# Router of a mixture-of-experts layer: its intermediate tiles in a PSUM bank instead of SBUF

## The chip, the cores and the metric

The kernel runs as one program on the 8 cores of one Trainium2 chip, without any exchange between them. Each core computes half of the 512 positions of one of 4 sequences. The metric is the device time in microseconds of the slowest core.

## The reference, cut to what matters

Four residual blocks follow one another: a state-space mixer, a ternary feed-forward layer, cross-attention, and a mixture of 8 experts with a router over 12 outputs. The change touches the router of the last one alone, where `x` is the normed input:

```python
logits = einsum('bsh,eh->bse', x, classifier_w)       # 12 per position
probs  = softmax(logits)
biased = probs + e_score_correction_bias
_, idx = top_k(biased, 2)
rw     = take_along_axis(probs, idx) * 1.5
w_full = sum(one_hot(idx, 12) * rw[..., None], axis=-2)
act    = silu(x @ gate_w[e]) * (x @ up_w[e])           # 8 experts, 256 wide
out    = sum over e of w_full[..., e] * (act @ down_w[e])
out    = out + x * sum(w_full[..., 8:])                # the 4 outputs without an expert
```

Everything is fp32 in and out. The kernel runs each large product as three fp32r products of high and low halves (`PASSES`), so each weight is split by two passes: ScalarE writes the rounded half, and GpSimd or VectorE subtracts it from the raw weight to give the low half.

## The kernel before

A core holds its 256 positions as two tiles of 128 (`TT` = 2). The program is written out engine by engine: each engine has one list of instructions in a fixed order, and semaphores join them. Nothing reorders them, so the order on each engine is that of the code.

The expert stage, on each engine:

- **PE** runs, for expert e = 0 to 7, `expert_up(e)` (48 matmuls of 256 columns, L1643, into banks 4 to 7) and then `expert_down(e-1)` (12 matmuls of 512 columns, helper `product`, L356, into banks 0 and 1 for even e, 2 and 3 for odd e). After `expert_up(0)` it computes the router's logits (L1668) and, between the two halves of `expert_up(1)`, turns them (`logits_turned`, L1675) into bank 2. `expert_down(e)` waits for `e_alo`, the low half of expert e's activations, and for e = 1 also for two of the router's links (`e_route`), as bank 2 is free by then.
- **ACT** makes the high halves of the weights (`expert_hi`, L849), `e_sil` (L917), the high half of the activations (`e_hs`, L923), and one router instruction, the exponential (L932).
- **POOL** makes the low halves of the gate and up weights (`expert_lo`, L582, 128x2048), and for expert 2 that of the down weight too (`split_down`, L394, 128x1024).
- **DVE** runs, for each expert, `expert_h` (L1271: product with the up half), `expert_alo` (L1276: low half of the activations, `e_hs <- e_h, e_hs`), the low half of expert e+2's down weight (L394), and `expert_add` (L1333) of the expert before. Between `expert_alo(0)` and `expert_h(1)` it runs the whole router.

The router on DVE is a chain of 21 `link`s. Each one is an instruction on 128x24 elements (two tiles of 12 outputs) or a reduction of them to 128x2; each increments `e_route` and the next waits for that, since it reads what the last wrote. In order: maximum and subtraction of the logits, (the exponential on ACT), sum, reciprocal, `probs` (L1302), `biased` (L1303); twice over: maximum, equality, times rank, maximum, pick (L1307 to L1311), with the first pick pushed out of the way between the two rounds (L1315); then the sum of the picks, times `probs`, scaling (L1321), and the sum over the last four (L1322). After it come two instructions on `x` (L1326), one for each tile. The values lie in 13 SBUF tiles `rt[i]` and 8 tiles `r1[i]`.

The helper that makes a link:

```python
def link(i):
    done[0] += 1
    i.then_inc(e_route, 1)
    dve.wait_ge(e_route, done[0])
```

Of the kernel before, what the change touches and what calls it, by code (L numbers as in the profile page):

```python
# [16 lines left out]
P = 128  # L17
# [32 lines left out]
ROUTE_SCALE = 1.5  # L50
FAR = 1e30
# [100 lines left out]
def build(nc, small_in, x_own, x_gate, ctxT_in, in_wT, dtT, ffn_w, down_s, value_w, attn_w, expert_w, out):  # L152
# [99 lines left out]
    rt = [sb(f"route{i}", [P, TT, TOTAL]) for i in range(13)]  # L252
    r1 = [sb(f"route_one{i}", [P, TT]) for i in range(8)]
# [50 lines left out]
    fn, cn, en = (Norm(sem, t) for t in ("fn", "cn", "en"))  # L304

# [91 lines left out]
    with nc.Block() as block:  # L397
# [223 lines left out]
        def _(act):  # L621
# [303 lines left out]
            for e in range(NE):  # L925
                expert_act(e)
                if e == 0:
                    act.wait_ge(e_lgT, 1)
                    nc.scalar.activation(lg_rows[:, :], bank[2][0:TOTAL, 0:T], ACT.Copy).then_inc(e_lgrow, 1)
                    expert_hi(2)  # L930
                    act.wait_ge(e_route, 2)
                    nc.scalar.activation(rt[1][:, :, :], rt[0][:, :, :], ACT.Exp).then_inc(e_exp, 1)  # L932
# [4 lines left out]
        def _(dve):  # L937
# [359 lines left out]
            link(nc.vector.reduce_max(r1[0][:, :], lg, AX_X))  # L1297
            link(nc.vector.tensor_tensor(rt[0][:, :, :], lg, over(r1[0]), ALU.subtract))
            dve.wait_ge(e_exp, 1)
            link(nc.vector.reduce_sum(r1[1][:, :], rt[1][:, :, :], AX_X))  # L1300
            link(nc.vector.reciprocal(r1[2][:, :], r1[1][:, :]))
            link(nc.vector.tensor_tensor(rt[2][:, :, :], rt[1][:, :, :], over(r1[2]), ALU.mult))  # L1302
            link(nc.vector.tensor_tensor(rt[3][:, :, :], rt[2][:, :, :], row(part("eb")), ALU.add))  # L1303
            biased, chosen = rt[3], []
            for c in range(2):
                top, same, key, key_max, pick = r1[3 + 2 * c], rt[4 + 4 * c], rt[5 + 4 * c], r1[4 + 2 * c], rt[6 + 4 * c]
                link(nc.vector.reduce_max(top[:, :], biased[:, :, :], AX_X))  # L1307
                link(nc.vector.tensor_tensor(same[:, :, :], biased[:, :, :], over(top), ALU.is_equal))
                link(nc.vector.tensor_tensor(key[:, :, :], same[:, :, :], row(rank[:, :]), ALU.mult))
                link(nc.vector.reduce_max(key_max[:, :], key[:, :, :], AX_X))  # L1310
                link(nc.vector.tensor_tensor(pick[:, :, :], row(rank[:, :]), over(key_max), ALU.is_equal))  # L1311
                chosen.append(pick)
                if c == 0:
                    rest = rt[7]
# [419 lines left out]
```

## Time and profile before

| | us |
|---|---|
| median of 3 runs (455.97 to 459.95) | 459.09 |
| the profiled execution's own time | 461.14 |
| its span, slowest core (1) | 459.3 |
| spans of cores 0 to 7 | 458.2, 459.3, 454.8, 454.9, 452.2, 450.1, 455.4, 457.0 |
| granted TensorE clock, cores 0 to 7 | 0.916, 0.923, 0.930, 0.926, 0.943, 0.947, 0.923, 0.926 |
| busy PE, DVE, ACT, POOL | 384.9, 339.2, 256.0, 281.5 |
| expert stage on core 1, from its first matmul to the end of the span | 371.1 to 459.3 |

A row of a timeline gives the start in us from the span's start, the length in us, the engine, the line of the kernel, the operation, what it writes and reads by the names of the program (`bank` is a PSUM bank, `route` and `route_one` are the router's SBUF tiles), the shape, the number of instructions that it merges, and, in brackets, how long the engine sat idle before it and what ended that. An instruction's length counts from when the engine took it up, so time in which it stood still inside the engine is part of its length. PEclk is the granted clock of TensorE, 1.00 being 2.4 GHz and 0.50 being 1.2 GHz.

### The profile page before, as it was taken

Reading aid. Unit: us, or ns where it says so; the run is one execution under the profiler, and the core shown is the slowest. Engines: PE = TensorE matmul, PEld = TensorE weight load, DVE = VectorE, ACT = ScalarE, POOL = GpSimd, SP = SyncE. Lnnn points to the kernel's source line nnn. Section 1 sums busy time; section 2 is a strip of 40 time slices with the busy share of each in tenths; the row PEclk is TensorE's granted clock in tenths of the full one; section 3 lists DMA queues with packets and bytes.
Section 4 is the critical chain, followed back from the end, with each engine's and each line's share of the span. In section 5 each row is a group of like instructions: output and inputs, shape, how many; then the busy total and the mean of one; then the engine's idle time right before and its main releaser. Section 6 shows DMA issues by size and latency. Waiting matters only on the chain.

```text
span 459.3 us, 6264 instructions; the slowest of 8 cores (450.1 to 459.3 us)
## 1 busy us (share of the span) xinstructions
PE 384.9 (84%) x2236; PEld 317.0 (69%) x2236; DVE 339.2 (74%) x498; ACT 256.0 (56%) x398; POOL 281.5 (61%) x175
## 2 busy tenths in 40 slices
PE   5775687777777978989898988989898889499997
PEld 1323555545525967968798887989787679499995
DVE  1889999999986535777677878777787566955353
ACT  3446477777761535463767568666757547143510
POOL 1565899998913468955565766786772346445440
PEclk9897799999976998999899999989999989888888
DMA  8929300000005264421345123221310012333301
GB/s 207 324 103 300 95 0 1 1 0 1 0 1 194 79 176 147 137 70 30 120 151 202 51 69 94 69 68 49 120 65 0 2 30 109 138 137 137 139 1 46
DMA packets 9103, 42.08 MB, mean 92 GB/s; under 512 B 976, under 2 KB 1104, under 8 KB 7408
## 3 DMA queue, kind: packets, MB, share of 16 engines
q1 hardware_dynamic: 9072, 41.68, 28.1%
q8 instruction: 18, 0.29, 0.3%
q14 instruction: 13, 0.11, 0.1%
HBM read 41.12 MB, written 0.56 MB: 91 GB/s over the span
## 4 chain that ended last, share of the span: by engine, by line
DVE 35%; PE 35%; issue 12%; ACT 8%; POOL 5%; DMA 4%; SPq 1%; DVEq 0%; ACTq 0%; POOLq 0%
PE bank L356 13%; PE bank L1643 8%; DVE state L1038 8%; DMA f_raw<-ffn_w 4%; PE bank L1453 4%; DVE c_kms L1091 2%; DVE y L1026 2%; DVE c_max L1163 2%; DVE c_pT L1105 2%; DVE c_kss L1087 2%; POOL f_w L498 2%; PE bank L1502 2%; PE bank L1559 2%; DVE c_nmax L1168 2%; ACT f_w L634 2%
## 5 line engine op out<-in xcount | busy, mean ns | idle before, releaser
L536 POOL TENSOR_TENSOR drive<-du,Brow 128x1024 f32<-128x1024 f32 (+1 forms) x34 | 75.8, 2266 | 3.4 <-DVE state L1038 1.7
L1038 DVE TENSOR_TENSOR_SCAN state<-bank,drive 128x512 f32<-128x512 f32 x64 | 72.8, 1191 | 0.0
L582 POOL TENSOR_TENSOR e_w<-e_raw,e_w 128x2048 fp32r<-128x2048 f32 (+1 forms) x9 | 40.9, 4540 | 34.7 <-ACT e_w L849 34.7
L713 ACT ACTIVATE bank<-delta,aneg 128x512 f32<-128x512 f32 x64 | 44.1, 692 | 20.9 <-DVE state L1038 19.3
L1643 PE MATMUL bank<-e_xT,e_w 128*128 128x256 f32 x384 | 51.8, 299 | 0.0
L1643 PEld LDWEIGHTS bank<-e_xT,e_w 128*128 128x128 f32 x384 | 51.2, 211 | 0.7
L384 POOL TENSOR_TENSOR c_w<-c_raw,c_w 128x1024 fp32r<-128x1024 f32 (+1 forms) x24 | 48.6, 2027 | 0.0
L577 POOL TENSOR_SCALAR c_p<-c_p,c_rsum 128x512 f32<-128x512 f32 x32 | 22.7, 723 | 31.7 <-DVE c_rsum L1175 31.7
L1453 PE MATMUL bank<-f_xT,f_w 128*128 128x256 f32 x264 | 35.3, 293 | 6.2 <-POOL f_w L498 6.2
L1453 PEld LDWEIGHTS bank<-f_xT,f_w 128*128 128x128 f32 x264 | 33.7, 197 | 9.1 <-POOL f_w L498 8.2
L1423 PE MATMUL bank<-ident,state 128*128 128x128 f32 x128 | 24.3, 295 | 17.3 <-DVE state L1038 17.3
L1423 PEld LDWEIGHTS bank<-ident,state 128*128 128x128 f32 x128 | 14.7, 144 | 33.9 <-DVE state L1038 27.9
L498 POOL TENSOR_TENSOR f_w<-f_raw,f_w 128x512 fp32r<-128x512 f32 x11 | 21.9, 1995 | 25.6 <-ACT f_w L634 25.6
L830 ACT ACTIVATE c_p<-bank,c_nmax,c_rq 128x512 f32<-128x512 f32 x32 | 24.7, 777 | 19.9 <-DVE c_nmax L1168 19.9
L356 PE MATMUL bank<-e_w,e_hs 128*128 128x512 f32 x96 | 27.5, 446 | 6.3 <-DVE e_hs L1276 6.3
L849 ACT ACTIVATE e_w<-e_raw 128x3072 fp32r<-128x3072 f32 (+1 forms) x10 | 22.6, 2256 | 10.3 <-PE bank L356 9.2
L356 PEld LDWEIGHTS bank<-e_w,e_hs 128*128 128x128 f32 x96 | 20.9, 225 | 10.6 <-DVE e_hs L1276 6.5
L1394 PE MATMUL bank<-v_w_first,ctxT 128*128 128x256 f32 x96 | 24.8, 405 | 3.8 <-ACT c_vraw L704 3.8
L356 PE MATMUL bank<-c_pT,c_vhi 128*128 128x256 f32 x120 | 23.8, 297 | 2.0 <-DVE c_pT L1105 2.0
L356 PE MATMUL bank<-c_w,c_ctx 128*128 128x256 f32 x192 | 25.4, 282 | 0.0
L1528 PE MATMUL bank<-c_xT,c_w 128*128 128x256 f32 x192 | 25.2, 286 | 0.0
L356 PE MATMUL bank<-c_k,c_q 128*128 128x512 f32 x96 | 24.9, 394 | 0.2 <-DVE c_q L1105 0.2
(187 smaller groups left out, 914.4 us busy)
## 6 DMA issues: line engine op xcount, KB each, us to landing
e_raw<-expert_w SPq DMA_DIRECT2D x8, 1536.0 KB, 8.2
f_raw<-ffn_w SPq DMA_DIRECT2D x11, 768.0 KB, 5.1
c_raw<-attn_w SPq DMA_DIRECT2D x16, 512.0 KB, 3.9
Brow<-B_rows SPq DMA_DIRECT2D x4, 1024.0 KB, 10.3
c_raw<-attn_w SPq DMA_DIRECT2D x8, 256.0 KB, 3.2
v_w_first<-value_w SPq DMA_DIRECT2D x1, 1536.0 KB, 16.2
state<-x_gate SPq DMA_DIRECT2D x1, 1024.0 KB, 11.0
ctxT<-ctxT SPq DMA_DIRECT2D x2, 256.0 KB, 3.8
```

The costliest lines, as they stand in the source:

```text
L356: i = nc.tensor.matmul(o, a, m, start=(n == 0), stop=(n == len(steps) - 1))
L384: eng.tensor_tensor(c_w[:, p % 2, 1, at:to], c_raw[:, at:to], c_w[:, p % 2, 0, at:to].bitcast(F32), ALU.subtract).then_inc(c_wlo[w], 1)
L498: nc.gpsimd.tensor_tensor(f_w[:, t % F_SPLIT, 1, 0], f_raw[:, t % F_RAW, 0], f_w[:, t % F_SPLIT, 0, 0].bitcast(F32), ALU.subtract).then_in ...
L536: nc.gpsimd.tensor_tensor(drive[:, n % 2, tiles], du[:, tiles, :], bc(Brow[:, n, :].unsqueeze(1), [P, tiles.stop - tiles.start, S]), ALU.m ...
L582: nc.gpsimd.tensor_tensor(e_w[e % E_SPLIT][:, 1, first:last], e_raw[:, e % E_RAW, first:last], e_w[e % E_SPLIT][:, 0, first:last].bitcast( ...
L713: nc.scalar.activation(bank[t][:, :], delta[:, t, :], ACT.Exp, scale=aneg[:, t * NS + n:t * NS + n + 1]).then_inc(a_decay, 1)
L1038: nc.vector.tensor_tensor_scan(state[:, n % 2, t, :], bank[t][:, :], drive[:, n % 2, t, :], 0.0, ALU.mult, ALU.add).then_inc(a_scan, 1)
L1394: last = nc.tensor.matmul(o[:, j * HW:(j + 1) * HW], ctxT[:, k, tile:tile + P], v_weight(p, k), start=(k == 0), stop=(k == CK - 1))
L1423: i = nc.tensor.transpose(bank[STATE_BANK + j][:, t * P:(t + 1) * P], state[:, n % 2, t, T + j * P:T + (j + 1) * P], ident[:, :])
L1453: i = nc.tensor.matmul(bank[4 + 2 * (t % 2) + which][:, 0:T], f_w[:, t % F_SPLIT, w, which, k * P:(k + 1) * P], f_xT[:, v, k, :], start=(n ...
L1528: i = nc.tensor.matmul(o[:, m * T:(m + 1) * T], weight(p, WQ, k * HW + m * HD, HD)[w], c_xT[:, v, k, :], start=(n == 0), stop=(n == len(ST ...
L1643: last = nc.tensor.matmul(bank[4 + 2 * (e % 2) + which][:, i * T:(i + 1) * T], e_w[e % E_SPLIT][:, w, which, k * EI + i * P:k * EI + (i + ...
```

## The change

Ten of the router's values now lie in bank 3 of PSUM, each a 128x2x12 piece of it: `shifted`, `exps`, `shares` (the former `probs`), `biased_first`, `biased_rest`, `same_first`, `same_rest`, `picked_second` and two with the largest keys. The others stay in SBUF under new names. Where an instruction reads two full tiles, the one is now in PSUM and the other in SBUF. ACT's exponential reads and writes PSUM. PE's `expert_down(1)`, which writes banks 2 and 3, now waits for all 21 links in place of 2. The change is described as a chain shortened by two links; the constant in the code is 21, and the order below has as many as before.

```diff
--- before.py
+++ after.py
@@ -48,6 +48,7 @@
 EW = DK * EI
 E_RAW, E_SPLIT = 2, 3
 ROUTE_SCALE = 1.5
+ROUTE_LINKS = 21
 FAR = 1e30
 
 PASSES = ((0, 0), (0, 1), (1, 0))
@@ -249,8 +250,13 @@
     cls = sb("cls", [P, 2, DK * TOTAL], F32R)
     rank = sb("rank", [P, TOTAL])
     lg_rows = sb("lg_rows", [TOTAL, T])
-    rt = [sb(f"route{i}", [P, TT, TOTAL]) for i in range(13)]
-    r1 = [sb(f"route_one{i}", [P, TT]) for i in range(8)]
+    picked_first = sb("picked_first", [P, TT, TOTAL])
+    picked_both = sb("picked_both", [P, TT, TOTAL])
+    rank_keys = [sb(f"rank_keys{i}", [P, TT, TOTAL]) for i in range(2)]
+    mixed = sb("mixed", [P, TT, TOTAL])
+    weights = sb("weights", [P, TT, TOTAL])
+    row_max, row_sum, row_inv, passed = (sb(s, [P, TT]) for s in ("row_max", "row_sum", "row_inv", "passed"))
+    top_probs = [sb(f"top_probs{i}", [P, TT]) for i in range(2)]
 
     sb = Plan(nc, middle, last)
     f_raw = sb("f_raw", [P, F_RAW, 3, D])
@@ -304,6 +310,12 @@
     fn, cn, en = (Norm(sem, t) for t in ("fn", "cn", "en"))
 
 
+    ROUTE_BANK = 3
+    (shifted, exps, shares, biased_first, biased_rest, same_first, same_rest, picked_second, top_keys_first, top_keys_rest) = (
+        bank[ROUTE_BANK][:, i * TT * TOTAL:(i + 1) * TT * TOTAL].rearrange("p (t e) -> p t e", e=TOTAL) for i in range(10))
+    top_keys = [k[:, :, 0] for k in (top_keys_first, top_keys_rest)]
+
+
     def row_stats(dve, n, j, ready, count, rows=None):
         dve.wait_ge(ready, count)
         nc.vector.bn_stats(bn_part[:, j, :], x[:, j, :] if rows is None else rows).then_inc(n.stats, 1)
@@ -929,7 +941,7 @@
                     nc.scalar.activation(lg_rows[:, :], bank[2][0:TOTAL, 0:T], ACT.Copy).then_inc(e_lgrow, 1)
                     expert_hi(2)
                     act.wait_ge(e_route, 2)
-                    nc.scalar.activation(rt[1][:, :, :], rt[0][:, :, :], ACT.Exp).then_inc(e_exp, 1)
+                    nc.scalar.activation(exps, shifted, ACT.Exp).then_inc(e_exp, 1)
                 if 1 < e and e + 2 < NE:
                     expert_hi(e + 2)
 
@@ -1294,36 +1306,31 @@
                 i.then_inc(e_route, 1)
                 dve.wait_ge(e_route, done[0])
 
-            link(nc.vector.reduce_max(r1[0][:, :], lg, AX_X))
-            link(nc.vector.tensor_tensor(rt[0][:, :, :], lg, over(r1[0]), ALU.subtract))
+            link(nc.vector.reduce_max(row_max[:, :], lg, AX_X))
+            link(nc.vector.tensor_tensor(shifted, lg, over(row_max), ALU.subtract))
             dve.wait_ge(e_exp, 1)
-            link(nc.vector.reduce_sum(r1[1][:, :], rt[1][:, :, :], AX_X))
-            link(nc.vector.reciprocal(r1[2][:, :], r1[1][:, :]))
-            link(nc.vector.tensor_tensor(rt[2][:, :, :], rt[1][:, :, :], over(r1[2]), ALU.mult))
-            link(nc.vector.tensor_tensor(rt[3][:, :, :], rt[2][:, :, :], row(part("eb")), ALU.add))
-            biased, chosen = rt[3], []
-            for c in range(2):
-                top, same, key, key_max, pick = r1[3 + 2 * c], rt[4 + 4 * c], rt[5 + 4 * c], r1[4 + 2 * c], rt[6 + 4 * c]
-                link(nc.vector.reduce_max(top[:, :], biased[:, :, :], AX_X))
-                link(nc.vector.tensor_tensor(same[:, :, :], biased[:, :, :], over(top), ALU.is_equal))
-                link(nc.vector.tensor_tensor(key[:, :, :], same[:, :, :], row(rank[:, :]), ALU.mult))
-                link(nc.vector.reduce_max(key_max[:, :], key[:, :, :], AX_X))
-                link(nc.vector.tensor_tensor(pick[:, :, :], row(rank[:, :]), over(key_max), ALU.is_equal))
-                chosen.append(pick)
+            link(nc.vector.reduce_sum(row_sum[:, :], exps, AX_X))
+            link(nc.vector.reciprocal(row_inv[:, :], row_sum[:, :]))
+            link(nc.vector.tensor_tensor(shares, exps, over(row_inv), ALU.mult))
+            link(nc.vector.tensor_tensor(biased_first, shares, row(part("eb")), ALU.add))
+            for c, (biased, same, pick) in enumerate(((biased_first, same_first, picked_first[:, :, :]),
+                                                      (biased_rest, same_rest, picked_second))):
+                link(nc.vector.reduce_max(top_probs[c][:, :], biased, AX_X))
+                link(nc.vector.tensor_tensor(same, biased, over(top_probs[c]), ALU.is_equal))
+                link(nc.vector.tensor_tensor(rank_keys[c][:, :, :], same, row(rank[:, :]), ALU.mult))
+                link(nc.vector.reduce_max(top_keys[c], rank_keys[c][:, :, :], AX_X))
+                link(nc.vector.tensor_tensor(pick, row(rank[:, :]), bc(top_keys[c].unsqueeze(2), wide), ALU.is_equal))
                 if c == 0:
-                    rest = rt[7]
-                    link(nc.vector.scalar_tensor_tensor(rest[:, :, :], pick[:, :, :], -FAR, biased[:, :, :],
-                                                        ALU.mult, ALU.add))
-                    biased = rest
-            link(nc.vector.tensor_tensor(rt[11][:, :, :], chosen[0][:, :, :], chosen[1][:, :, :], ALU.add))
-            link(nc.vector.tensor_tensor(rt[12][:, :, :], rt[11][:, :, :], rt[2][:, :, :], ALU.mult))
-            weights = rt[4]
-            link(nc.vector.tensor_scalar(weights[:, :, :], rt[12][:, :, :], ROUTE_SCALE, gains[:, 3:4], ALU.mult, ALU.mult))
-            link(nc.vector.reduce_sum(r1[7][:, :], weights[:, :, NE:TOTAL], AX_X))
-
+                    link(nc.vector.scalar_tensor_tensor(biased_rest, pick, -FAR, biased, ALU.mult, ALU.add))
+            link(nc.vector.tensor_tensor(picked_both[:, :, :], picked_second, picked_first[:, :, :], ALU.add))
+            link(nc.vector.tensor_tensor(mixed[:, :, :], shares, picked_both[:, :, :], ALU.mult))
+            link(nc.vector.tensor_scalar(weights[:, :, :], mixed[:, :, :], ROUTE_SCALE, gains[:, 3:4], ALU.mult, ALU.mult))
+            link(nc.vector.reduce_sum(passed[:, :], weights[:, :, NE:TOTAL], AX_X))
+
+            assert done[0] == ROUTE_LINKS
             dve.wait_ge(c_x, TT)
             for j in range(TT):
-                nc.vector.scalar_tensor_tensor(x[:, j, :], xn[:, j, :], r1[7][:, j:j + 1], x[:, j, :], ALU.mult, ALU.add
+                nc.vector.scalar_tensor_tensor(x[:, j, :], xn[:, j, :], passed[:, j:j + 1], x[:, j, :], ALU.mult, ALU.add
                                                ).then_inc(e_zx, 1)
 
             def expert_add(e):
@@ -1653,7 +1660,7 @@
                 pe.wait_ge(e_wlo_down, e + 1)
                 if e == 1:
 
-                    pe.wait_ge(e_route, 2)
+                    pe.wait_ge(e_route, ROUTE_LINKS)
                 need(pe, e_x, (e - 1) * TT)
                 for j in range(TT):
                     product(bank[2 * (e % 2) + j][:, :],
```

No instruction moves on any engine. DVE's order in the router, from the link after the reciprocal, before:

```order
L1302 TENSOR_TENSOR route2_119<-route1_118,route_one2_132 128x24
L1303 TENSOR_TENSOR route3_120<-route2_119,small_55 128x24
L1307 TENSOR_REDUCE route_one3_133<-route3_120 128x2
L1308 TENSOR_TENSOR route4_121<-route3_120,route_one3_133 128x24
L1309 TENSOR_TENSOR route5_122<-route4_121,rank_115 128x24
L1310 TENSOR_REDUCE route_one4_134<-route5_122 128x2
L1311 TENSOR_TENSOR route6_123<-rank_115,route_one4_134 128x24
L1315 SCALAR_TENSOR_TENSOR route7_124<-route6_123,route3_120 128x24
```

and the same eight places after the change:

```order
L1314 TENSOR_TENSOR bank3<-bank3,row_inv_125 128x24
L1315 TENSOR_TENSOR bank3<-bank3,small_55 128x24
L1318 TENSOR_REDUCE top_probs0_127<-bank3 128x2
L1319 TENSOR_TENSOR bank3<-bank3,top_probs0_127 128x24
L1320 TENSOR_TENSOR rank_keys0_119<-bank3,rank_115 128x24
L1321 TENSOR_REDUCE bank3<-rank_keys0_119 128x2
L1322 TENSOR_TENSOR picked_first_117<-rank_115,bank3 128x24
L1324 SCALAR_TENSOR_TENSOR bank3<-picked_first_117,bank3 128x24
```

Before, every two-tile link reads two SBUF tiles; now each has `bank3` as the one of its inputs, or writes to it. The number of links and their order are the same.

## Rows read from the trace of the kernel before

**Rows 1.** Timeline of PE, core 1: start, us, instructions [idle before, releaser].

```profile
388.47 5.92 PE L1643 MATMUL bank<-e_xT,e_w 128*128 128x256 f32 x48
400.70 4.73 PE L356 MATMUL bank<-e_w,e_hs 128*128 128x512 f32 x12 [6.32 <-DVE e_hs L1276]
...
411.29 3.33 PE L356 MATMUL bank<-e_w,e_hs 128*128 128x512 f32 x12
...
420.85 3.32 PE L356 MATMUL bank<-e_w,e_hs 128*128 128x512 f32 x12
```

**Rows 2.** Timeline of DVE, core 1, same columns.

```profile
383.01 0.18 DVE L1298 TENSOR_TENSOR route<-bank,route_one 128x24 f32<-128x24 f32 x1
384.36 0.18 DVE L1300 TENSOR_REDUCE route_one<-route 128x2 f32<-128x24 f32 x1 [1.17 <-ACT route L932]
...
384.78 2.75 DVE L1302 TENSOR_TENSOR route<-route,route_one 128x24 f32<-128x24 f32 x1
387.56 2.33 DVE L1303 TENSOR_TENSOR route<-route,small 128x24 f32<-128x24 f32 x1
...
391.87 0.18 DVE L1310 TENSOR_REDUCE route_one<-route 128x2 f32<-128x24 f32 x1
392.08 4.22 DVE L1311 TENSOR_TENSOR route<-rank,route_one 128x24 f32<-128x24 f32 x1
...
396.77 0.24 DVE L1321 TENSOR_SCALAR route<-route,gains 128x24 f32<-128x24 f32 x1
397.05 0.16 DVE L1322 TENSOR_REDUCE route_one<-route 128x2 f32<-128x8 f32 x1
...
399.95 0.69 DVE L1276 TENSOR_TENSOR e_hs<-e_h,e_hs 128x512 fp32r<-128x512 f32 x1 [0.70 <-ACT e_hs L923]
...
422.50 1.27 DVE L1276 TENSOR_TENSOR e_hs<-e_h,e_hs 128x512 fp32r<-128x512 f32 x1 [0.70 <-ACT e_hs L923]
```

**Rows 3.** Timeline of POOL, core 1.

```profile
382.87 4.62 POOL L582 TENSOR_TENSOR e_w<-e_raw,e_w 128x2048 fp32r<-128x2048 f32 x1 [8.28 <-ACT e_w L849]
387.45 2.41 POOL L394 TENSOR_TENSOR e_w<-e_raw,e_w 128x1024 fp32r<-128x1024 f32 x1
391.66 4.61 POOL L582 TENSOR_TENSOR e_w<-e_raw,e_w 128x2048 fp32r<-128x2048 f32 x1 [1.80 <-ACT e_w L849]
...
417.65 5.58 POOL L582 TENSOR_TENSOR e_w<-e_raw,e_w 128x2048 fp32r<-128x2048 f32 x1 [3.60 <-ACT e_w L849]
```

**Rows 4.** Chain that ended last, core 1: start, us, what.

```profile
397.91 0.75 DVE x L1326
```

**Rows 5.** Timeline of DVE, core 1, attention stage.

```profile
313.87 1.60 DVE L1091 TENSOR_SCALAR c_kms<-c_kss 128x4 f32<-128x4 f32 x1
```

**Rows 6.** Timeline of POOL, core 1, attention stage.

```profile
313.06 2.39 POOL L384 TENSOR_TENSOR c_w<-c_raw,c_w 128x1024 fp32r<-128x1024 f32 x1
```

**Rows 7.** Groups of ACT by line and form: busy us, mean ns.

```profile
L713 ACT ACTIVATE bank<-delta,aneg 128x512 f32<-128x512 f32 x64 | 44.1, 692 | 20.9 <-DVE state L1038 19.3 <-DVE delta L1012 1.6
...
L766 ACT ACTIVATE c_k<-bank,gqk 128x512 fp32r<-128x512 f32 x16 | 10.9, 690 | 1.1 <-PE bank L1502 0.6
...
L704 ACT ACTIVATE c_vraw<-bank 128x512 f32<-128x512 f32 x16 | 9.3, 582 | 3.4 <-issue 2.2 <-PE bank L1394 1.2
```

**Rows 8.** Windows, core 1: us, busy and count by engine, PEclk, DMA.

```profile
370.30:373.70 3.40, 3.40 (x15) 3.11 (x16) 2.68 (x4) 2.17 (x4) 3.40 (x1) 0.50 0.00 0
```

**Rows 9.** Windows, core 2.

```profile
366.20:374.10 7.90, 7.74 (x58) 6.69 (x59) 5.80 (x6) 3.24 (x6) 4.59 (x1) 1.00 0.00 0
```

**Rows 10.** Windows, core 4.

```profile
401.50:449.00 47.50, 46.89 (x317) 42.48 (x315) 25.57 (x29) 17.32 (x15) 22.40 (x4) 1.00 0.27 100
```

**Rows 11.** Windows, core 6.

```profile
408.50:450.00 41.50, 41.50 (x254) 38.88 (x253) 19.39 (x22) 13.79 (x12) 18.53 (x4) 0.81 0.21 77
```

**Rows 12.** Timeline of PE, core 4.

```profile
417.12 2.96 PE L356 MATMUL bank<-e_w,e_hs 128*128 128x512 f32 x12
...
425.68 2.91 PE L356 MATMUL bank<-e_w,e_hs 128*128 128x512 f32 x12
```

## The prediction

> **What bounds the kernel now.** I read the spans of the cores first (core 1 is the slowest), then PE's timeline from the last weight product of attention to the end. In the expert stage PE runs without a hole but for one: after `expert_up(2)`, which ends at 388.47 + 5.92 = 394.39, it sits idle for 6.32 us until DVE's low half of expert 1's activations [rows 1]. All eight cores have this hole, of 6.3 or 6.7 us. After it PE is the bound to the end: from 411.29 to 420.85 a pair of `up` and `down` takes 9.56 us with nothing idle [rows 1]. So an earlier end of that hole moves everything behind it.
>
> The hole is DVE's. The instruction that PE waits for starts at 399.95 and ends at 400.64 [rows 2]; ahead of it on DVE stands the router's chain of 21 links. A link is 0.18 us long, and from one to the next it is 0.215 us (the reduction at 391.87 is followed by the pick at 392.08 [rows 2]). Three links of the same 128x24 size take 2.75, 2.33 and 4.22 us. Laid beside POOL's timeline they have one cause: each ends within 0.04 us of the end of a POOL instruction. 384.78 + 2.75 = 387.53 against 382.87 + 4.62 = 387.49; 387.56 + 2.33 = 389.89 against 387.45 + 2.41 = 389.86; 392.08 + 4.22 = 396.30 against 391.66 + 4.61 = 396.27 [rows 2, 3]. All three read two SBUF tiles. The subtraction at 383.01 reads PSUM and SBUF while the same POOL instruction runs, and takes 0.18; so does the reduction at 391.87, with one SBUF input [rows 2, 3]. So a DVE instruction with two SBUF inputs stands still until POOL's present instruction is over, and one with PSUM and SBUF does not.
>
> **The change, part by part.** *Links.* The order is unchanged and there are 21 links, as before, not 19. Two fewer would have been worth 2 x 0.215 = 0.43 us, and as below even that would be hidden. What changes is the inputs: of links 3 to 19, none has two SBUF inputs any more.
>
> *The chain without its stalls.* Link 3 starts at 384.36, as now, since the logits and the exponential come before it. Link 20, the scaling L1321, is 17 links on: 384.36 + 17 x 0.215 = 388.02, in place of 396.77 [rows 2]. That is 8.75 us earlier, but it is not the gain.
>
> *What is late next, first time.* Link 20 reads and writes SBUF alone. Such an instruction of 128x4, 313.87 to 315.47, was held until POOL's 313.06 + 2.39 = 315.45 [rows 5, 6], so it too stands still behind POOL, here behind the down-weight split that ends at 389.86 [rows 3]. If it did not, the next two-SBUF instruction, L1326 on `x`, would. So link 21 comes at 389.93, not at 388.25. From link 21 (397.05) the second L1326 (397.91 [rows 4]) is 0.86 away: it starts at 390.79, ends at 391.5, and is clear of POOL's next instruction at 391.66 [rows 3], which depends on ACT and PE alone and stays.
>
> *What is late next, second time.* From link 21 to the instruction that PE waits for it is 399.95 - 397.05 = 2.90 us [rows 2], so it would start at 389.93 + 2.90 = 392.83. It reads two SBUF tiles, and POOL is at work from 391.66 to 396.27. A large one ends later than POOL by its own work: the one at 422.50 ended at 423.77, and POOL at 417.65 + 5.58 = 423.23, so 0.54 later [rows 2, 3]. It ends at 396.27 + 0.54 = 396.8 in place of 400.64. **This term is 3.8 us.** Of 8.75 us, 4.9 are eaten by two POOL instructions. PE's hole becomes 6.32 - 3.8 = 2.5 us.
>
> *PE's wait for 21 links* costs nothing: link 21 ends at about 390.1, and PE is waiting for DVE's later instruction anyway. Without that cover PE would wait for the chain alone, still over at 390.1.
>
> *Writing PSUM.* Nine links write PSUM; the trace has no DVE instruction that does. The nearest rows are ACT's on 128x512: with a scale per partition, SBUF to PSUM takes 0.692 and PSUM to SBUF 0.690; the plain copy from PSUM 0.582 [rows 7]. So a write costs from nothing to 0.11 us, together 0 to 1.0 us. I take nothing, from the pair of the same form. Even 1.0 us is covered: link 20 may be 389.86 - 388.02 = 1.84 us late before anything moves. The Trainium skill's page "VectorE: DVE Perf Modes" (Specifications) says that VectorE sits closer to SBUF, which speaks against the change. By that rule the upper end holds, and the sum stays, since the 1.84 us cover it.
>
> *The clock.* Behind the hole PE now runs slowly: from 400.70 to 411.29, one `down` and one `up`, it takes 10.59 us [rows 1] where later 9.56 suffice, and 425.68 - 417.12 = 8.56 on core 4, which has a granted clock of 1.00 [rows 10, 12]. If a 2.5 us hole leaves the clock alone, the same work takes 9.56 or 8.56, and 1.0 to 2.0 us more are won. If it falls, little or nothing is. The trace shows both for a hole of 2.4 us, the one before the expert stage: core 1 went to 0.50 for 3.4 us, core 2 stayed at 1.00 [rows 8, 9]. The former costs 3.4/2 = 1.7 us, which leaves 8.56 + 1.7 to 9.56 + 1.7, or +0.3 to -0.7. Most cores fell there as core 1 did, but with only small transposes around the hole; here full matmuls stand on both sides. I take about one in three of the gain, 0.6 us; the slowest core is rather one whose clock fell. Bounds: -0.7 to +2.0.
>
> The granted clock is 0.81, between the two levels, on core 6 and 1.00 on core 4 of the same die [rows 10, 11]. The Trainium skill's page "TensorE: Matmul & The Clock Gate" (Part 1) has a limiter that takes a whole die to 13/16 once three of its cores run dense matmuls. The value agrees, the whole die does not. By that rule a shorter rest would bring 0.81 at once, and the pair takes 9.56: a gain of 1.0, inside the bounds.
>
> **Sum:** 3.8 + 0.6 = 4.4 us. The profiled execution would be 461.14 - 4.4 = 456.7. It stands 2.05 above the median of the runs, so against the median: 459.09 - 4.4 = **454.7 us**.
>
> **Rivals.** *No stall is lifted* (the hold is not about where the inputs lie, or an output in SBUF is held too): the two links at 384.78 and 387.56 would still be long, and the time is 459. Against it stands the 0.18 us link at 383.01, which reads PSUM, writes SBUF and runs beside POOL. Chance 0.08.
>
> *The chain grows in PSUM and misses its place.* If the nine writes cost over 0.3 us each, 9 x 0.3 = 2.7 us, the second L1326 starts after 391.66 and is held to 396.8. Then `e_h`, ACT's half and `e_hs` follow as now, 400.64 - 398.66 = 1.98 us from the end of L1326: 398.8. The gain is 1.8 us, the time 457.3. Against it are the ACT rows. Chance 0.08.
>
> *Slower: a write to PSUM by DVE holds the next read back long.* PE now waits for the whole chain through DVE's order. Without stalls link 21 would end at 384.36 + 19 x 0.215 = 388.4, against 397.2 now; it decides from 8.8/9 = 0.98 us per write on. At 1.5 us per write the chain ends at 401.9, and the kernel needs 4.7 us more, 463.8. Nothing in the trace is near that. Chance 0.04, in which I include that all eight cores lose the 4.4 us to a lower clock in earlier stages.
>
> *Two links fewer, as described:* 454.7 all the same.
>
> **Chances and range.** The forecast has 0.80. A measurement of this kernel tells about 1%, 4.6 us, from no change, so the line is 454.5, just below the forecast; of the 0.80, 0.42 lie beyond it and 0.38 above. Within 1% are also both rivals of less or no gain: 0.38 + 0.16 = 0.54. Slower 0.04. The range: at the fast end 3.8 + 2.0 = 5.8, thus 453.3, and a margin of 0.7 for the spread of the medians (the runs shown lie 4 us apart): 452.6. At the slow end 3.8 - 0.7 = 3.1, thus 456.0, extended to the late chain at 457.3 and rounded to 457.6.
>
> **What would show each step.** Links 5 and 6 at 0.2 us beside POOL's instruction: the inputs decide. Link 20 long, its end with POOL's down split: the first hold. `e_hs` for expert 1 about 4 us long, ending 0.5 us behind POOL's low half of expert 3: the second hold. PE's hole of 2.5 us, and PEclk behind it: 0.50 or not. A pitch between links above 0.215 us would be the price of PSUM. The prediction is wrong if POOL's instruction of expert 3 does not hold `e_hs` (the gain would then be up to 400.64 - 394.4 = 6.2 us), or if it starts ahead of the second L1326.

## The result, and the profile after

The changed kernel takes 451.98 us (median; 450.57 to 452.11), against 457.85 us (455.97 to 459.95) for the kernel before in the same comparison: a ratio of 0.9874, with a 95% interval of 0.9836 to 0.9913, so 5.9 us less. Two later comparisons of the same two kernels gave 0.9831 [0.9804, 0.9858] and 0.9817 [0.9775, 0.9859], that is 7.8 and 8.4 us less by the ratio. Ratios, the times given beside them and the shares of cores below leave out the few executions in which one die was slower than the other, for the kernels with the change or a reordering at a mean granted clock of 0.79 to 0.84. The forecast was 4.4 us less and 454.7 us, with a range from 452.6. The time lies below that range: **the prediction was wrong**. Its mechanism stands, as the rows below show, and its term for the clock was too small.

First DVE, core 2 (the slowest core after), from the middle of the router's chain on; columns as in [rows 2].

```profile
380.87 0.19 DVE L1314 TENSOR_TENSOR bank<-bank,row_inv 128x24 f32<-128x24 f32 x1
381.09 0.19 DVE L1315 TENSOR_TENSOR bank<-bank,small 128x24 f32<-128x24 f32 x1
...
383.51 0.19 DVE L1322 TENSOR_TENSOR bank<-rank,bank 128x24 f32<-128x24 f32 x1
...
384.17 1.84 DVE L1327 TENSOR_SCALAR weights<-mixed,gains 128x24 f32<-128x24 f32 x1
386.04 0.16 DVE L1328 TENSOR_REDUCE passed<-weights 128x2 f32<-128x8 f32 x1
386.24 1.42 DVE L1333 SCALAR_TENSOR_TENSOR x<-xn,passed,x 128x512 f32<-128x512 f32 x2
...
388.96 4.13 DVE L1288 TENSOR_TENSOR e_hs<-e_h,e_hs 128x512 fp32r<-128x512 f32 x1 [0.70 <-ACT e_hs L935]
```

And POOL in the same stretch of the same core.

```profile
379.01 4.63 POOL L594 TENSOR_TENSOR e_w<-e_raw,e_w 128x2048 fp32r<-128x2048 f32 x1 [8.71 <-ACT e_w L861]
383.57 2.40 POOL L406 TENSOR_TENSOR e_w<-e_raw,e_w 128x1024 fp32r<-128x1024 f32 x1
387.97 4.58 POOL L594 TENSOR_TENSOR e_w<-e_raw,e_w 128x2048 fp32r<-128x2048 f32 x1 [1.99 <-ACT e_w L861]
```

The three links that took 2.75, 2.33 and 4.22 us [rows 2] now take 0.19 us each, beside the same instructions of POOL. Two holds have taken their place. The scaling L1327 reads and writes SBUF alone (its second input is the per-partition `gains`): it ends at 384.17 + 1.84 = 386.01, and POOL's split of the down weight at 383.57 + 2.40 = 385.97. The low half of expert 1's activations ends at 388.96 + 4.13 = 393.09, POOL's next instruction at 387.97 + 4.58 = 392.55, so it comes 0.54 later. The second `x` instruction is over at 386.24 + 1.42 = 387.66, ahead of 387.97. From one link to the next it is 0.22 us, where it was 0.215 with SBUF tiles.

Now PE, the same core, columns as in [rows 1].

```profile
384.77 6.57 PE L1650 MATMUL bank<-e_xT,e_w 128*128 128x256 f32 x48
393.14 4.36 PE L368 MATMUL bank<-e_w,e_hs 128*128 128x512 f32 x12 [1.81 <-DVE e_hs L1288]
397.31 6.11 PE L1650 MATMUL bank<-e_xT,e_w 128*128 128x256 f32 x48
...
412.25 3.33 PE L368 MATMUL bank<-e_w,e_hs 128*128 128x512 f32 x12
...
421.81 3.33 PE L368 MATMUL bank<-e_w,e_hs 128*128 128x512 f32 x12
```

The hole ahead of `expert_down(1)` is 1.81 us on this core, whose `up(2)` took 6.57 us where it had been 5.92, as all of it ran at a granted clock of 0.81 (383.3 to 391.9 in the windows below); on the others the hole is up to 2.46 us. It was 6.32 [rows 1]. So the two holds and the hole came out as forecast, all some 3.7 us earlier in the program, since the earlier stages differ by that much between these two executions.

**The clock behind the hole.** The windows of core 2 follow, columns as in [rows 8]; 0.50 is the lower of the two levels (1.2 GHz), 1.00 the upper (2.4 GHz), and 0.81 lies between them.

```profile
236.00:241.60 5.60, 5.60 (x36) 5.18 (x36) 5.57 (x9) 3.54 (x6) 5.30 (x4) 0.81 0.01 3
383.30:391.90 8.60, 8.04 (x55) 7.56 (x53) 7.69 (x10) 3.89 (x3) 6.61 (x3) 0.81 0.51 183
394.50:397.90 3.40, 3.40 (x11) 2.72 (x10) 2.33 (x4) 0.90 (x2) 0.00 (x0) 0.50 0.64 222
397.90:410.30 12.40, 12.38 (x93) 11.53 (x92) 6.23 (x7) 7.10 (x5) 6.69 (x2) 1.00 0.37 141
410.30:428.20 17.90, 17.90 (x113) 16.84 (x113) 8.10 (x11) 7.40 (x5) 10.08 (x3) 0.81 0.34 126
428.20:448.70 20.50, 17.20 (x110) 15.06 (x108) 10.38 (x13) 2.46 (x4) 5.58 (x1) 1.00 0.07 26
```

Before, the slowest core stood at 0.81 from 3.7 us behind its window at 0.50 to the end of its work, 50.9 us; core 1 of the kernel before:

```profile
397.60:404.40 6.80, 3.70 (x9) 2.93 (x10) 5.41 (x9) 1.75 (x3) 0.00 (x0) 0.50 0.05 11
408.10:459.00 50.90, 47.91 (x290) 44.35 (x288) 24.02 (x28) 14.68 (x14) 22.32 (x4) 0.81 0.21 76
```

After, core 2 has no such stretch. Its 17.9 us at 0.81 begin 12.4 us behind the window at 0.50, end before the work does, and come in a row of bursts: all four cores 0 to 3 have them from 235 us on, long before the hole, with 31.7 to 35.4 us at 0.81 on each core in those that start ahead of 380 us. Cores 4 to 7 have none. None of the other 13 profiles has any 0.81 ahead of 380 us, so the early bursts at least have nothing to do with the router or the hole. They seem to cost little: the spans of the two groups of cores have medians of 447.5 and 446.5 us. Core 4 of the changed kernel, same columns:

```profile
236.00:241.60 5.60, 3.85 (x33) 3.65 (x31) 5.60 (x9) 3.49 (x9) 3.76 (x2) 1.00 0.17 35
393.00:396.40 3.40, 3.35 (x8) 2.67 (x9) 3.05 (x4) 0.32 (x1) 0.00 (x0) 0.54 0.07 12
396.40:447.10 50.70, 46.96 (x317) 42.47 (x315) 26.23 (x29) 17.54 (x15) 22.41 (x4) 1.00 0.28 104
```

**The sum of the two profiles.** The spans differ by 459.3 - 448.7 = 10.6 us. PE's `up(2)` ends 394.39 - 391.34 = 3.05 us earlier: that is upstream of everything the change touches, and belongs to these two executions (the own time of the profiled execution of before is 461.14, that of after 450.57, which is below its median). The hole is 6.32 - 1.81 = 4.5 us shorter; 0.65 us of that is only `up(2)` ending later at its clock of 0.81, and 3.86 are left, as on core 4. From the moment PE goes on to the end of the span it was 459.3 - 400.70 = 58.6 us and is 448.7 - 393.14 = 55.6 us: 3.0 us that the prediction had put at 0.6.

### The profile page after: what moved, and what is told of

It reads as the page before. It is cut to its first block, busy times and chain, and to the rows that moved or that the text cites. A ratio compares the mean times of both kernels' runs of the same rounds, so it can differ in the third digit from the quotient of the medians.

```text
span 448.7 us, 6264 instructions; the slowest of 8 cores (443.8 to 448.7 us)
## 1 busy us (share of the span) xinstructions
PE 385.2 (86%) x2236; PEld 315.1 (70%) x2236; DVE 333.6 (74%) x498; ACT 254.8 (57%) x398; POOL 280.6 (63%) x175
## 4 chain that ended last, share of the span: by engine, by line
DVE 33%; PE 33%; issue 11%; ACT 10%; POOL 8%; DMA 3%; SPq 1%; DVEq 0%; ACTq 0%; POOLq 0%
PE bank L368 12%; PE bank L1650 8%; DVE state L1050 7%; POOL f_w L510 4%; ACT f_w L646 3%; DMA f_raw<-ffn_w 3%; POOL f_raw L504 3%; DVE c_kms L1103 2%; DVE c_max L1175 2%; DVE c_pT L1117 2%; DVE c_kss L1099 2%; DVE y L1038 2%; PE bank L1460 2%; DVE c_nmax L1180 2%; PE bank L1509 2%
## 5 line engine op out<-in xcount | busy, mean ns | idle before, releaser
L1650 PE MATMUL bank<-e_xT,e_w 128*128 128x256 f32 x384 | 51.5, 297 | 0.0
L1460 PE MATMUL bank<-f_xT,f_w 128*128 128x256 f32 x264 | 34.0, 285 | 6.2 <-POOL f_w L510 6.2
L1460 PEld LDWEIGHTS bank<-f_xT,f_w 128*128 128x128 f32 x264 | 32.0, 188 | 9.7 <-POOL f_w L510 9.1
L1401 PE MATMUL bank<-v_w_first,ctxT 128*128 128x256 f32 x96 | 26.2, 422 | 4.0 <-ACT c_vraw L716 4.0
L368 PE MATMUL bank<-e_w,e_hs 128*128 128x512 f32 x96 | 25.7, 423 | 1.8 <-DVE e_hs L1288 1.8
L1535 PE MATMUL bank<-c_xT,c_w 128*128 128x256 f32 x192 | 26.9, 299 | 0.0
L368 PE MATMUL bank<-c_k,c_q 128*128 128x512 f32 x96 | 25.9, 407 | 0.2 <-DVE c_q L1117 0.2
L1535 PEld LDWEIGHTS bank<-c_xT,c_w 128*128 128x128 f32 x192 | 25.4, 209 | 0.6 <-ACT c_xT L776 0.2
L566 POOL TENSOR_TENSOR c_rk<-c_kms,minus_half 128x4 f32<-128x4 f32 x16 | 21.7, 1361 | 4.6 <-DVE c_kms L1103 3.3
```

Source lines behind the costliest of these rows:

```text
L368: i = nc.tensor.matmul(o, a, m, start=(n == 0), stop=(n == len(steps) - 1))
L1401: last = nc.tensor.matmul(o[:, j * HW:(j + 1) * HW], ctxT[:, k, tile:tile + P], v_weight(p, k), start=(k == 0), stop=(k == CK - 1))
L1460: i = nc.tensor.matmul(bank[4 + 2 * (t % 2) + which][:, 0:T], f_w[:, t % F_SPLIT, w, which, k * P:(k + 1) * P], f_xT[:, v, k, :], start=(n ...
L1535: i = nc.tensor.matmul(o[:, m * T:(m + 1) * T], weight(p, WQ, k * HW + m * HD, HD)[w], c_xT[:, v, k, :], start=(n == 0), stop=(n == len(ST ...
L1650: last = nc.tensor.matmul(bank[4 + 2 * (e % 2) + which][:, i * T:(i + 1) * T], e_w[e % E_SPLIT][:, w, which, k * EI + i * P:k * EI + (i + ...
```

## The experiments

The theory that I tested: a DVE instruction with two inputs in SBUF stands still until POOL's present instruction ends, one with an input in PSUM does not, and the time follows the length of PE's hole. The rivals: it is the length of the chain or PSUM itself that matters, or the clock gives the gain whatever the hole. Beside each time I give the share of core runs (one core in one execution) whose mean granted clock is below 0.938. The means lie in two groups, near 0.926 and near 0.947, and the profiled ones of the first group are those with the long stretch at 0.81, but for two things: cores 0 to 3 of the first profile of the changed kernel are in it by their bursts, and one core with the stretch has 0.938. For the kernel before it is 111 of 128, 59 of 80 and 83 of 104.

**One link back to SBUF.** The exponentials are written to SBUF, so that the fifth link again reads two SBUF tiles; all else is the changed kernel.

```diff
-            nc.scalar.activation(exps, shifted, ACT.Exp)
+            nc.scalar.activation(exps_sb[:, :, :], shifted, ACT.Exp)
...
-            link(nc.vector.tensor_tensor(shares, exps, over(row_inv), ALU.mult))
+            link(nc.vector.tensor_tensor(shares, exps_sb[:, :, :], over(row_inv), ALU.mult))
```

> The changed kernel, but the exponentials lie in SBUF again, so that one link (shares) reads two SBUF tiles. Theory (a DVE instruction with two SBUF inputs stands still until POOL's present instruction is over): that link takes about 2.7 us and ends within 0.05 us of the end of POOL's 128x2048 split, the 15 links behind it stay at 0.19 us, link 20 starts 2.5 us later, too late to be held by POOL's 128x1024 split, the second instruction on x starts after POOL's split for expert 3 and is held until that is over, and PE's hole before expert_down(1) grows from 2.2 to about 4.2 us: 2.0 to 2.5 us slower than the changed kernel, a ratio to the kernel before of 0.992. Rival (PSUM tiles make the chain faster in some other way, each link by itself): one link moved back costs at most one of the three stalls, under 0.2 us once the others are gone, ratio 0.987.

DVE of core 4, the slowest:

```profile
379.87 2.79 DVE L1315 TENSOR_TENSOR bank<-exps_sb,row_inv 128x24 f32<-128x24 f32 x1
382.69 0.19 DVE L1316 TENSOR_TENSOR bank<-bank,small 128x24 f32<-128x24 f32 x1
...
385.76 0.24 DVE L1328 TENSOR_SCALAR weights<-mixed,gains 128x24 f32<-128x24 f32 x1
...
386.24 5.72 DVE L1334 SCALAR_TENSOR_TENSOR x<-xn,passed,x 128x512 f32<-128x512 f32 x2
```

The link takes 2.79 us though it writes PSUM; the next, with PSUM inputs, 0.19. It ends at 382.66, with POOL's instruction, which ended at 377.99 + 4.62 = 382.61. So the inputs decide, not the output. The chain is late, misses POOL's gap, and the `x` pair is held for 5.72 us; PE's hole is 4.50 us. Ratio 0.9937 [0.9913, 0.9961]: 2.9 us of the gain are left, with one link of 24 columns moved back; the theory had 0.992, the rival 0.987. Share 10 of 32.

**A longer DVE prefix: 11 and 8 reductions.** The changed kernel with reductions of a 128x512 SBUF tile (one SBUF input; 0.60 us each, also beside POOL) ahead of `expert_h(1)`. Nothing of the router changes, only when PE goes on.

```diff
...
+            for i in range(11):
+                nc.vector.reduce_max(spare[:, i:i + 1], xn[:, 0, :], AX_X)
             for e in range(1, NE):
                 expert_h(e)
```

> The changed kernel with 11 reductions of 128x512 in SBUF (one input each) between the router and expert 1's product on DVE. They put expert 1's low half of activations back to where the kernel before had it, so that PE's hole is about 6.3 us again, with the router as in the change. Theory A (all of the gain comes through that hole, 3.8 us of idle time and about 2 us of clock behind it): time equal to the kernel before, ratio 0.997 to 1.003, the granted clock falls for 6.8 us behind the hole, and the long stretch at 0.81 to the end is back. Theory B (the part of the gain above 3.8 us is not tied to the hole, the spread of the clock from one execution to the next): ratio 0.995 to 0.996, two us below the kernel before.

> The same with 8 reductions: PE's hole about 4.4 us. Theory A: between the two, the clock falls for 3.4 us in most cores and 6.8 us in some, 2.5 to 4 us slower than the changed kernel, ratio 0.993 to 0.996. Theory B: 1.9 us slower than the changed kernel and no more, ratio 0.9915.

The hole became 5.7 us with eleven and 4.0 us with eight. The ratios are 0.998 [0.9953, 1.0007] and 0.9909 [0.9879, 0.9939]. With eleven the whole gain is gone, though every link is as fast as in the changed kernel and the hole is still 0.6 us shorter than before. The share is 70 of 80 with eleven and 13 of 56 with eight. So 1.7 us of hole moved 3.3 us of time: the first sign that the hole's length has a price beyond itself. With eight the ratio alone came out as the rival had it (0.9915) and not where the theory had it (0.993 to 0.996), though its interval reaches 0.9939. It does not decide between them.

**The same three again, side by side.** Eleven, eight and none, in one comparison on one chip.

> The changed kernel with 11 reductions once more, on one chip with the one with 8 and the changed kernel itself. PE's hole 5.7 us. If the long stretch at 0.81 hangs on the hole, about 85% of its cores have a mean clock under 0.938, and it is 6 to 7 us slower than the changed kernel, though only 3.3 us of idle time separate them. If it hangs on the chip or the moment, the three kernels of this call have the same share of such cores, and they stand 3.3 and 1.6 us apart.

> The same with 8 reductions, hole 4.0 us. If the stretch hangs on the hole: 20 to 35% of its cores under 0.938, 3 to 4 us slower than the changed kernel.

> The changed kernel, hole 2.2 to 2.5 us. If the stretch hangs on the hole: under 15% of its cores below 0.938, ratio 0.983 to 0.987.

| Reductions added | PE's hole | ratio to before | time (median) | core runs below 0.938 |
|---|---|---|---|---|
| 11 | 5.7 us | 0.9986 [0.9967, 1.0004] | 458.38 us | 71 of 80 |
| 8 | 4.0 us | 0.9902 [0.987, 0.9934] | 454.74 us | 3 of 32 |
| none | 2.45 us | 0.9817 [0.9775, 0.9859] | 450.78 us | 0 of 24 |

The share with eight, 3 of 32, lies below the 20 to 35% that I had expected. The windows of the slowest cores, columns as in [rows 8]. Eleven, core 0, the fall and then the rest:

```profile
397.30:404.10 6.80, 3.62 (x9) 2.85 (x10) 5.49 (x8) 1.70 (x3) 0.00 (x0) 0.50 0.06 11
407.20:458.70 51.50, 48.66 (x296) 45.11 (x294) 23.91 (x28) 15.34 (x14) 22.30 (x4) 0.81 0.21 79
```

Eight, core 4:

```profile
396.50:403.30 6.80, 5.58 (x14) 4.42 (x15) 4.44 (x6) 1.56 (x3) 0.00 (x0) 0.50 0.38 113
403.30:452.90 49.60, 45.88 (x312) 41.50 (x311) 25.53 (x28) 17.25 (x14) 22.41 (x4) 1.00 0.24 92
```

None, core 2:

```profile
396.40:399.80 3.40, 3.40 (x9) 2.66 (x8) 2.70 (x5) 0.63 (x1) 0.00 (x0) 0.50 0.63 182
399.80:449.90 50.10, 46.25 (x314) 41.89 (x312) 25.75 (x29) 17.23 (x14) 22.43 (x4) 1.00 0.27 93
```

From 5.7 to 4.0 us of hole the 0.50 window stays 6.8 us long and the 51.5 us at 0.81 go: 1.7 us of hole give 3.6 us of time. From 4.0 to 2.45 the window at 0.50 halves and nothing stands at 0.81 in either: 1.5 us of hole give 4.0 us (the second median is of three executions). Here the windows show PE at 0.50 for longer with work in it: 5.58 us of busy PE against 3.40, of which half would be lost, about 1.1 us. That and the hole make 2.6 us; the other 1.4 us are not accounted for, and lie within the intervals of the two ratios (each some 1.5 to 1.9 us wide to either side).

**The changed kernel again**, in another comparison.

> The changed kernel once more, to be compared on one chip with the variants of it. Expected of it: ratio 0.985 to 0.990 as before, PE's hole ahead of expert_down(1) 1.8 to 2.5 us, and its granted clock, over several executions, between that of the kernel with 8 reductions (hole of 4 us) and that of the reordered one (no hole). If the clock hangs on the hole, 10 to 50% of its cores have a mean clock below 0.938; in the kernel before it was 87%, in the reordered one none.

0.9831 [0.9804, 0.9858]; the hole 2.45 us; 1 of 40 core runs below 0.938, and no 0.81 in the profile. In the first comparison it was 16 of 32: cores 0 to 3 in each of the four executions, the cores that have the bursts in the profile. That is not the stretch that follows a hole. The changed kernel took 451.98, 451.77 and 450.78 us in the three comparisons, the kernel before 457.85, 459.09 and 459.06. So the smaller gain of the first is for the most part, 1.2 us, a faster kernel before; the clocks of its executions there are not on record.

**One more tile to PSUM.** The tile that the scaling reads is put into the bank as well, which takes the first of the two new holds away.

```diff
-            link(nc.vector.tensor_tensor(mixed[:, :, :], shares, picked_both[:, :, :], ALU.mult))
-            link(nc.vector.tensor_scalar(weights[:, :, :], mixed[:, :, :], ROUTE_SCALE, gains[:, 3:4], ALU.mult, ALU.mult))
+            link(nc.vector.tensor_tensor(mixed, shares, picked_both[:, :, :], ALU.mult))
+            link(nc.vector.tensor_scalar(weights[:, :, :], mixed, ROUTE_SCALE, gains[:, 3:4], ALU.mult, ALU.mult))
```

> The changed kernel with the product of link 19 in PSUM, so that link 20 reads PSUM and is not held. Expected if holds only move: link 20 takes 0.24 us instead of 1.84, and the first instruction on x, with two SBUF inputs, takes about 2.0 us instead of 0.75 in its place, since POOL's 128x1024 split ends when it ends; e_hs at the same place, no time won (ratio as the changed kernel within 0.002). Rival (the 1.8 us at link 20 are on the path): 1.6 us faster.

DVE of core 3, the slowest:

```profile
386.32 0.24 DVE L1327 TENSOR_SCALAR weights<-bank,gains 128x24 f32<-128x24 f32 x1
...
386.80 2.56 DVE L1333 SCALAR_TENSOR_TENSOR x<-xn,passed,x 128x512 f32<-128x512 f32 x2
...
390.65 4.41 DVE L1288 TENSOR_TENSOR e_hs<-e_h,e_hs 128x512 fp32r<-128x512 f32 x1 [0.70 <-ACT e_hs L935]
```

The scaling takes 0.24 us and the hold moves to the next instruction with two SBUF inputs, the first on `x`, as the prediction said that it would. The two holds are not added up: each ends when POOL's instruction ends. The time is that of the changed kernel: 0.9838 [0.9805, 0.987].

**ACT's order alone.** ACT makes the high half of expert 1's activations before it splits expert 3's weights, so POOL starts on expert 3 later.

```diff
-                if e == 1:
-                    expert_hi(3)
                 act.wait_ge(e_act, e + 1)
                 need(act, e_down, (e - 1) * TT)
                 nc.scalar.activation(e_hs[:, e % 2, 0, :], e_h[:, e % 2, :], ACT.Copy).then_inc(e_ahi, 1)
+                if e == 1:
+                    expert_hi(3)
```

> The changed kernel with one difference: ACT makes the high half of expert 1's activations ahead of expert 3's weights. e_hs of expert 1 is then not held by POOL (its split starts later), PE starts expert_down(1) without a hole, and the idle time comes 2.8 us later, ahead of expert_up(3), which waits for POOL's split: 2 to 3 us there. If only the sum of idle time counts, ratio as the changed kernel, within 0.003. If a hole costs clock only where nothing of PE's work lies in it, 1 to 2 us faster than the changed kernel.

There is no hole ahead of `expert_down(1)` any more, so `e_hs` runs ahead of POOL: the second hold is POOL's, as said. The hole comes back before the next `up`, which waits for POOL. PE, core 0:

```profile
396.79 8.58 PE L1650 MATMUL bank<-e_xT,e_w 128*128 128x256 f32 x48 [4.02 <-POOL e_w L594]
```

Its 4.02 us are more than the 2 to 3 expected. Ratio 0.9848 [0.9818, 0.9878], 0 of 32: no better than the changed kernel.

**Both, and the `x` pair later: a version that beats both kernels.** Scaling from PSUM, the two `x` instructions (`expert_none`, until now ahead of the loop) behind `e_hs` of expert 1, and ACT's order as above.

```diff
                 expert_h(e)
                 expert_alo(e)
+                if e == 1:
+                    expert_none()
```

> The changed kernel with both remaining holds taken out of PE's way: the product of link 19 lies in PSUM too, so that link 20 has one PSUM input; the two instructions on x come behind expert 1's low half of activations on DVE; and ACT makes the high half of expert 1's activations ahead of expert 3's weights. If the two holds (1.8 us at link 20, 4.1 us at e_hs) are what is left of the hole, e_hs of expert 1 is done before expert_up(2) ends, PE has no hole there (at most 0.3 us before expert_up(3), for POOL), the clock does not fall, and the time is 1.8 to 2.5 us of hole and 1.4 us of clock less: about 448.5, ratio 0.980. If the fall of the clock does not hang on this hole: ratio 0.983. If POOL's split of expert 3, now later, holds up expert_up(3): ratio 0.985.

PE, core 7, the slowest:

```profile
386.53 5.92 PE L1653 MATMUL bank<-e_xT,e_w 128*128 128x256 f32 x48
392.29 2.91 PE L368 MATMUL bank<-e_w,e_hs 128*128 128x512 f32 x12
396.37 5.95 PE L1653 MATMUL bank<-e_xT,e_w 128*128 128x256 f32 x48 [1.17 <-POOL e_w L594]
```

All of the expert stage runs at 1.00; the window of core 0:

```profile
380.00:444.00 64.00, 59.61 (x403) 53.96 (x401) 36.51 (x56) 24.12 (x22) 34.25 (x7) 1.00 0.29 107
```

The ratio is 0.9749 [0.9733, 0.9764], 447.82 us: 11.5 us less than before. I had expected 0.980, and a wait of at most 0.3 us ahead of `up(3)`. The largest idle stretch of PE is 1.17 us, and 0 of 40 core runs are below 0.938.

**The last 1.17 us.** The same, with DVE's low half of expert 3's down weight (`expert_lo_down`) moved behind `e_hs` of expert 2, so that POOL's split for expert 3 starts ahead of it.

```diff
                 if e == 1:
                     expert_none()
-                if e + 2 < NE:
+                if e == 2:
+                    expert_lo_down(3)
+                if e > 1 and e + 2 < NE:
                     expert_lo_down(e + 2)
```

> The reordered kernel (product in PSUM, the two instructions on x and ACT's weights moved back), and on DVE the low half of expert 3's down weight behind expert 2's low half of activations, so that POOL's split for expert 3 starts first and takes 4.6 instead of 5.6 us. The hole of 1.2 us ahead of expert_up(3) goes to 0.2: 1 us faster than the reordered kernel, ratio 0.972 to 0.974. Rival: the load of expert 5's weights, which waits for that low half, starts 5 us later (397 instead of 392) and holds up expert_up(5): no gain or up to 1 us slower, ratio 0.975 to 0.977.

PE, core 7:

```profile
397.59 5.94 PE L1655 MATMUL bank<-e_xT,e_w 128*128 128x256 f32 x48 [0.22 <-POOL e_w L594]
```

The wait is 0.22 us, as expected, but 0.9747 [0.9712, 0.9782] cannot be told from 0.9749: the interval is 1.6 us to either side, for an effect of 1 us. Inconclusive. The two profiles show that the hold goes both ways, though: POOL's split for expert 3 takes 4.61 us here and 5.57 in the version before, where DVE's low half of the down weight (two SBUF inputs, 1.2 us) had started just ahead of it.

**Without PSUM.** The kernel before, all tiles in SBUF, with `expert_h(1)` and `e_hs` of expert 1 put ahead of the fifth link, and ACT's order as above.

```diff
+            expert_h(1)
+            expert_alo(1)
             link(nc.vector.tensor_tensor(rt[2][:, :, :], rt[1][:, :, :], over(r1[2]), ALU.mult))
...
-                expert_h(e)
-                expert_alo(e)
+                if e > 1:
+                    expert_h(e)
+                    expert_alo(e)
```

> The kernel before, its router wholly in SBUF, with expert 1's product and low half of activations taken ahead of link 5 on DVE, and ACT's high half of activations ahead of expert 3's weights. If the gain is the hole and not the PSUM tiles as such, PE has no hole ahead of expert_down(1); the router's remaining links run later, one of them held by POOL's split for expert 3 to its end, and with them expert 2's product, so that PE waits about 2 us ahead of expert_down(2). Sum of PE's idle time 2 to 3 us, as in the changed kernel: ratio 0.980 to 0.988. If PSUM is what counts: ratio 0.995 to 1.000.

DVE of core 7, the slowest:

```profile
389.26 4.49 DVE L1317 SCALAR_TENSOR_TENSOR route<-route,route 128x24 f32<-128x24 f32 x1
```

And PE of the same core:

```profile
401.67 3.01 PE L356 MATMUL bank<-e_w,e_hs 128*128 128x512 f32 x12 [1.45 <-DVE e_hs L1276]
...
409.24 8.74 PE L1646 MATMUL bank<-e_xT,e_w 128*128 128x256 f32 x48 [4.55 <-POOL e_w L582]
```

It gives 0.9901 [0.9867, 0.9934], where I had expected 0.980 to 0.988; 0.995 to 1.000 would have spoken for PSUM as such. The links are still held (4.49 us), without a hole ahead of `expert_down(1)`. I had missed that ACT's split of expert 4 waits behind the late `e_hs` of expert 2, so that POOL is late by 4.55 us at `up(4)`. Its idle time, 1.45 + 4.55 = 6.0 us, is nearly the 6.32 of before, and yet it is 4.5 us faster by its ratio, and 0 of 48 core runs are below 0.938. The clock still falls to 0.50, for 6.8 us behind the second piece. So the sum of PE's idle time doesn't bring the 0.81; where it is seen it stands behind a single long hole, which is gone here.

## Why the prediction was wrong, and where it was right

*What holds a link.* Right: shown by the 0.19 us links beside POOL and by the one link put back, which took 2.79. The Trainium skill's page "SBUF — State Buffer" (Who interferes with whom) states the same rule, that a DVE instruction with two SBUF inputs contends with a GpSimd one that reads SBUF; the trace agrees, with 2.79 us against 0.19.

*Two links fewer.* There are 21 still; the words of the change don't fit the code, as the prediction had it.

*First hold.* Right in kind and place: 1.84 us, ended by POOL's down split. Taking it away alone won nothing.

*Second hold and hole.* Right: `e_hs` held for 4.13 us, over 0.54 us behind POOL; the hole 1.8 to 2.46 us where 2.5 was forecast. The term of 3.8 us measured 3.9 between the cores 4 of the two profiles (6.32 - 2.46).

*PE's wait for 21 links.* Right: it costs nothing. Link 21 ends at 386.20 on core 2, PE's `up(2)` at 391.34.

*Writes to PSUM.* Taken as free. They cost about 0.01 us per instruction (0.19 against 0.18), and 0.005 us in the pitch. The rule that the prediction quoted from the Trainium skill's page "VectorE: DVE Perf Modes" (Specifications), that VectorE sits closer to SBUF, comes to no more than these 0.01 us here.

*The clock: the step that failed.* It was taken at 0.6 us, between -0.7 and +2.0. It has two parts, and the prediction looked at one. PE of core 4 before, which never stood at 0.81:

```profile
397.93 4.65 PE L356 MATMUL bank<-e_w,e_hs 128*128 128x512 f32 x12 [6.32 <-DVE e_hs L1276]
...
408.09 2.89 PE L356 MATMUL bank<-e_w,e_hs 128*128 128x512 f32 x12
```

And core 4 after:

```profile
393.05 4.46 PE L368 MATMUL bank<-e_w,e_hs 128*128 128x512 f32 x12 [2.46 <-DVE e_hs L1288]
...
403.02 2.93 PE L368 MATMUL bank<-e_w,e_hs 128*128 128x512 f32 x12
```

The pair behind the hole took 408.09 - 397.93 = 10.16 us and takes 403.02 - 393.05 = 9.97: 0.2 us. The clock falls to 0.50 all the same, for a shorter time. The second part is the stretch at 0.81 that followed it. The prediction took 9.56 us a pair for a property of the stage, the same before and after, although its own rows had core 4 at 1.00 and 8.56 a pair over the same work. From PE's going on to the end of the span it is 58.6 us on the slowest core before, and 452.2 - 397.93 = 54.3 on core 4. After, it is 55.6 us on the slowest core of the first profile, with one burst in it, and 449.9 - 395.61 = 54.3 on that of the later one. So up to 4.3 us hang on this stretch. In the later comparison the sum is 3.9 us for the hole and 4.3 for the stretch at 0.81, 8.2 us, where the ratio gives 8.4.

Of the 2.7 us by which the forecast of 454.7 missed, 459.09 - 457.85 = 1.24 us are not the mechanism's: the median of the kernel before was lower in the comparison than in the runs shown. The other 5.87 - 4.4 = 1.5 us are the clock term, 2.1 us in this comparison where 0.6 was taken, just beyond the upper bound of 2.0; in the later comparisons it is some 4. That the first came so near the range is luck: with the kernel before at 459.09 again, its ratio would even give 453.3 us, inside it, for a clock term less than a third of the measured one.

*The limiter.* The prediction quoted the Trainium skill's page "TensorE: Matmul & The Clock Gate" (Part 1), a limiter that takes a whole die to 13/16 once three of its cores run dense matmuls. The value is 0.81 here too, in two patterns. The bursts on all of cores 0 to 3 fit that rule in taking the whole die, though they last some 5 us each up to the expert stage and the matmuls go on between them. The long stretch behind the hole does not: before, cores 6 and 7 had it and 4 and 5 of the same die did not. Nor is it brought by dense matmuls alone: the version with PE busy for 59.61 of 64 us has it in 0 of 40 core runs. One further execution of that version, which is not counted in these, had cores 0 to 3 at mean clocks of 0.79 to 0.84; no trace shows it.

**What stays open.** In the profiled executions the stretch at 0.81 stands behind a single hole of 5.7 to 6.7 us on 22 of 24 cores, behind one of 4.5 us on 2 of 8, and, the bursts left aside, behind one of 4.0 us or less on none. By the mean clocks of all core runs the shares are 10 of 32 at 4.5 us and 16 of 88 at 4.0. The runs don't show why, nor why cores with the same hole differ. What brought the bursts in the first comparison, which no other profile has, is open as well; it may be the chip.

## What to carry to other kernels

Where short DVE instructions last as long as POOL's present one, look at where their inputs lie: one input in PSUM frees them, for about 0.01 us each. Then find the next instruction with two SBUF inputs, since the hold moves there; here the gain came in full only once the order on DVE and ACT let that instruction run ahead of POOL. When a change shortens a hole of the engine with the clock gate, cost what the clock does until the end of the kernel, on every core, and not only in the next few microseconds.

## What I had not expected of the hardware

That one idle hole of 5.7 us is followed by some 50 us at a granted clock of 0.81 (71 of 80 core runs), and one of 4.0 us is not (3 of 32), at a price of 3.6 us for 1.7 us of hole. That 6.0 us of idle time in two pieces brings no such stretch (0 of 48). That a clock of 0.81 also came in bursts on the four cores of one die, from 150 us ahead of the hole on. And that a multiplication of 128x24 elements, of 0.18 us by itself, put back in SBUF, costs half of the gain or more (0.9937 against 0.9874 to 0.9817, in different comparisons).
